# Audio tower on one core: the last groups' gates and expert layers in another order on five engines

## What was changed

On TensorE the gate transposes, spreads, biases and last layers of groups G-3 and G-2 are cut up by expert pair and placed between the layers of group G-1. Group G-1's router logits stand ahead of its expert layers, and its pairs are taken in the order 0, 2, 1 with pair 1's second layer last. Both `keep_clock` calls behind the loop are gone. The gate transposes of the last three groups write ring[1] and not zb[0]; group G-1's first layers use the OM banks where OB stood, and its second layers OM and ZB where OB and OM stood. A `weighted_read` semaphore for pairs 0 and 1, and `biases_in_psum`, let `weigh` and `gate_t_copy` wait for less. ScalarE and VectorE follow the same order: `make_gate(G-2)` stands ahead of `a_add(G-1)`, `o_add(G-3)` and `weigh(G-2, 2)` stand inside the router arithmetic of G-1, and `h2_relu(G-1, 1)` stands behind the last `gate_t_copy`.

```diff
--- before.py
+++ after.py
@@ -159,6 +159,7 @@
         o_ps = banks[:, OB:OB + 2, 0:2 * D]
         QS_BANKS = (ring, om)
         H1_BANKS = (RING, OB, ZB)
+        LAST_H1_BANKS = (RING, OM, ZB)
 
         def gate_columns(part):
 
@@ -207,18 +208,26 @@
         h1_made = [sem(f"h1_made{e}") for e in range(EP)]
         h2_in_psum = [sem(f"h2_in_psum{e}") for e in range(EP)]
         h2_made = [sem(f"h2_made{e}") for e in range(EP)]
-        gt_in_psum, gt_copied, o_in_psum, o_added = (
-            sem(n) for n in ("gt_in_psum", "gt_copied", "o_in_psum", "o_added"))
+        gt_in_psum, gt_copied, biases_in_psum, o_in_psum, o_added = (
+            sem(n) for n in ("gt_in_psum", "gt_copied", "biases_in_psum", "o_in_psum", "o_added"))
         gate_in_psum = [sem(f"gate_in_psum{e}") for e in range(EP)]
         h2_weighted = [sem(f"h2_weighted{e}") for e in range(EP)]
+        weighted_read = [sem(f"weighted_read{e}") for e in range(EP - 1)]
 
         H2_BANKS = (ring, ob, om)
+        LAST_H2_BANKS = (ring, om, zb)
 
         def h_bank(k):
             return zb[0] if k < G - 1 else ring[0]
 
-        def h2_place(e, side):
-            return H2_BANKS[e][side], slice(0, NH)
+        def gt_bank(k):
+            return zb[0] if k < G - 3 else ring[1]
+
+        def h1_bank(k, e):
+            return (H1_BANKS if k < G - 1 else LAST_H1_BANKS)[e]
+
+        def h2_bank(k, e, side):
+            return (H2_BANKS if k < G - 1 else LAST_H2_BANKS)[e][side][:, 0:NH]
 
         REST_LOADED = 16 * 26
 
@@ -473,7 +482,7 @@
                 act.wait_ge(h1_in_psum[e], k + 1)
                 if k:
                     act.wait_ge(h2_in_psum[e], k)
-                eng.activation(h1[:, e, :, :], halves_of(H1_BANKS[e]), ACT.Relu,
+                eng.activation(h1[:, e, :, :], halves_of(h1_bank(k, e)), ACT.Relu,
                                bias=b1_sb[:, e:e + 1]).then_inc(h1_made[e], 1)
 
             def l_exp(k):
@@ -489,16 +498,15 @@
                 if k >= 2:
                     act.wait_ge(h2_weighted[e], k - 1)
                 for side in range(2):
-                    bank, cols = h2_place(e, side)
-                    done = eng.activation(h2[k % 2][:, 2 * e + side, :], bank[:, cols], ACT.Relu,
+                    done = eng.activation(h2[k % 2][:, 2 * e + side, :], h2_bank(k, e, side), ACT.Relu,
                                           bias=b2_sb[:, 2 * e + side:2 * e + side + 1])
                 done.then_inc(h2_made[e], 1)
 
             def gate_t_copy(k):
                 act.wait_ge(gt_in_psum, k + 1)
                 if k:
-                    act.wait_ge(o_in_psum, k)
-                eng.copy(gate_t[:, :, 0:ROWS + 1], zb[0][0:64, 0:256].rearrange("p (k c) -> p k c", k=2)[:, :, 0:ROWS + 1]
+                    act.wait_ge(biases_in_psum, k)
+                eng.copy(gate_t[:, :, 0:ROWS + 1], gt_bank(k)[0:64, 0:256].rearrange("p (k c) -> p k c", k=2)[:, :, 0:ROWS + 1]
                          ).then_inc(gt_copied, 1)
 
             act.wait_ge(rows_in_psum, 1)
@@ -566,24 +574,24 @@
             h1_relu(G - 2, 1)
             h2_relu(G - 2, 0)
             h2_relu(G - 2, 1)
+            probs_exp(G - 2)
             z_copy(G - 1, 2)
             z_copy(G - 1, 3)
             h2_relu(G - 2, 2)
-            probs_exp(G - 2)
             gate_t_copy(G - 3)
             a_square(G - 1)
             gate_t_copy(G - 2)
             h_feat_copy(G - 1)
             rh_relu(G - 1)
+            l_exp(G - 1)
             h1_relu(G - 1, 0)
+            h1_relu(G - 1, 2)
+            probs_exp(G - 1)
+            h2_relu(G - 1, 0)
             h1_relu(G - 1, 1)
-            l_exp(G - 1)
-            h1_relu(G - 1, 2)
-            h2_relu(G - 1, 0)
-            h2_relu(G - 1, 1)
-            probs_exp(G - 1)
             h2_relu(G - 1, 2)
             gate_t_copy(G - 1)
+            h2_relu(G - 1, 1)
 
         @block.vector
         def _(dve):
@@ -754,10 +762,12 @@
             def weigh(k, e):
                 dve.wait_ge(h2_made[e], k + 1)
                 dve.wait_ge(gate_in_psum[e], k + 1)
-                if e == 0 and k:
+                if k == 0:
+                    dve.wait_ge(cleared, 7)
+                elif e == EP - 1:
                     dve.wait_ge(o_in_psum, k)
-                elif e == 0:
-                    dve.wait_ge(cleared, 7)
+                else:
+                    dve.wait_ge(weighted_read[e], k)
                 eng.tensor_tensor(h2w[:, 2 * e:2 * e + 2, :, 0:T].rearrange("p e c t -> p (e c) t"),
                                   gate_banks[e][:, 0:2 * GP * GW].rearrange("p (c t) -> p c t", t=GW)[:, :, 0:T],
                                   h2[k % 2][:, 2 * e:2 * e + 2, :].rearrange("p e (c t) -> p (e c) t", c=GP),
@@ -879,21 +889,22 @@
             compare(G - 2)
             pick(G - 2)
             invert_picked(G - 2)
+            make_gate(G - 2)
             a_add(G - 1)
             centre_a(G - 1)
             weigh(G - 3, 0)
             a_variance(G - 1)
             weigh(G - 3, 1)
-            make_gate(G - 2)
             weigh(G - 3, 2)
             normalise_a(G - 1)
-            o_add(G - 3)
-            for e in range(EP):
-                weigh(G - 2, e)
+            weigh(G - 2, 0)
+            weigh(G - 2, 1)
             add_logits(G - 1)
             centre_logits(G - 1)
+            o_add(G - 3)
             make_probs(G - 1)
             compare(G - 1)
+            weigh(G - 2, 2)
             pick(G - 1)
             invert_picked(G - 1)
             make_gate(G - 1)
@@ -1067,7 +1078,16 @@
 
             def h1_products(k, e):
                 pe.wait_ge(h_feat_made, k + 1)
-                if e == 0 and k < G - 1:
+                if k == G - 1:
+                    if e == 0:
+                        pe.wait_ge(gt_copied, k)
+                    elif e == 1:
+                        pe.wait_ge(l_added, k + 1)
+                        pe.wait_ge(h2_weighted[2], k)
+                    else:
+                        pe.wait_ge(h2_weighted[0], k)
+                        pe.wait_ge(h2_weighted[1], k)
+                elif e == 0:
                     pe.wait_ge(qs_copied[0][0], k + 2)
                     pe.wait_ge(qs_copied[0][1], k + 2)
                 elif e == 1:
@@ -1076,15 +1096,12 @@
                         pe.wait_ge(o_added, k - 1)
                     if k == G - 2:
                         pe.wait_ge(l_added, k + 1)
-                elif e == 2 and k == G - 1:
-                    pe.wait_ge(h2_weighted[0], k)
-                    pe.wait_ge(h2_weighted[1], k)
                 elif e == 2 and k >= 2:
                     pe.wait_ge(h2_weighted[0], k - 1)
                     pe.wait_ge(h2_weighted[1], k - 1)
                 for par in range(2):
                     for half in range(2):
-                        done = mm(banks[top(par), H1_BANKS[e] + half, 0:NH], w1_w[top(half), e, 64 * par:64 * par + 64],
+                        done = mm(banks[top(par), h1_bank(k, e) + half, 0:NH], w1_w[top(half), e, 64 * par:64 * par + 64],
                                   h_feat[top(half)].rearrange("p k c t -> p (k c t)"), start=True, stop=True)
                 done.then_inc(h1_in_psum[e], 1)
 
@@ -1093,26 +1110,24 @@
                 if e == 2 and k < G - 1:
                     pe.wait_ge(om_masked[2], k + 2)
                     pe.wait_ge(om_masked[3], k + 2)
-                elif e == 2:
-                    pe.wait_ge(h2_weighted[2], k)
-                    pe.wait_ge(l_added, k + 1)
                 for half in range(2):
                     for side in range(2):
-                        bank, cols = h2_place(e, side)
-                        done = mm(bank[top(half), cols], w2_w[top(side), e, :], h1[top(side), e, half, :],
+                        done = mm(h2_bank(k, e, side)[top(half)], w2_w[top(side), e, :], h1[top(side), e, half, :],
                                   start=True, stop=True)
                 done.then_inc(h2_in_psum[e], 1)
 
             def gate_transposes(k):
                 pe.wait_ge(gate_split, k + 1)
-                if k < G - 2:
+                if k < G - 3:
                     pe.wait_ge(z_copied[2], k + 3)
+                elif k == G - 3:
+                    pe.wait_ge(h2_made[0], k + 2)
                 elif k == G - 2:
-                    pe.wait_ge(h2_weighted[0], k)
+                    pe.wait_ge(gt_copied, k)
                 else:
-                    pe.wait_ge(h1_made[2], k + 1)
+                    pe.wait_ge(h2_made[0], k + 1)
                 for j in range(2):
-                    done = tr(zb[0][0:64, 128 * j:128 * j + ROWS + 1],
+                    done = tr(gt_bank(k)[0:64, 128 * j:128 * j + ROWS + 1],
                               gate_parts[0:ROWS + 1, j, :, :].rearrange("p r c -> p (r c)"),
                               ident[0:ROWS + 1, 0:ROWS + 1])
                 done.then_inc(gt_in_psum, 1)
@@ -1128,8 +1143,10 @@
                     pe.wait_ge(h2_made[2], k + 2)
```

(49 more changed lines are left out.)

## The computation

```python
h = layernorm(patches(x) @ W.T + b) * gamma + beta
s = layernorm(h)
h = h + attention(s, Q, E)             # 8 heads, causal mask, no softmax
f = layernorm(h)
rh = relu(f @ router_w1 + router_b1)
p = softmax(rh @ router_w2 + router_b2)            # 6 experts
top_w, top_i = top_k(p, 2); weights = softmax(top_w)
h1 = relu(f @ w1[e] + b1[e]); h2 = relu(h1 @ w2[e] + b2[e])
out = h + sum over the two picked experts of weight * (h2 @ w3[e] + b3[e])
```

## Baseline

| what | value |
|---|---|
| median of 3 runs | 154.79 us |
| the profiled execution's own time | 155.8 us |
| its span in the profile | 153.8 us |
| TensorE matmul busy | 127.5 us, 83% |
| TensorE weight loads busy | 107.2 us, 70% |
| VectorE busy | 101.8 us, 66% |
| ScalarE busy | 74.6 us, 48% |
| GpSimd busy | 48.8 us, 32% |
| chain that ended last, share on TensorE | 61% |
| chain that ended last, share on VectorE | 15% |

### Profiler output for the unedited kernel

One profiled execution on the slowest core, in us unless ns is written; L12 is line 12 of the kernel. 1 busy time (PEld: TensorE's weight loads), 2 busy tenths in 40 slices (PEclk: granted clock), 3 DMA queues, 4 the chain that ended last, 5 costly groups with the idle time before them and its releaser, 6 DMA issues.

```text
span 153.8 us, 7030 instructions
## 1 busy us (share of the span) xinstructions
PE 127.5 (83%) x2966; PEld 107.2 (70%) x2966; DVE 101.8 (66%) x315; ACT 74.6 (48%) x210; POOL 48.8 (32%) x73
## 2 busy tenths in 40 slices
PE   1889747956995699989999999999998997986970
PEld 0678644944793579867987789688767976964860
DVE  5564663159447686966797599759974978767440
ACT  0522512246655584559446853873585349318100
POOL 5643534055325341714180437134540200020000
PEclk9999995699999999999999999999999999999998
DMA  2631315100000000030003000100100010000001
GB/s 66 155 81 22 56 30 112 39 0 6 0 4 2 4 0 4 4 76 4 4 6 76 5 0 8 27 4 4 24 4 6 4 24 4 4 15 13 16 12 28
DMA packets 12228, 3.68 MB, mean 24 GB/s; under 512 B 9190, under 2 KB 12198, under 8 KB 12198
## 3 DMA queue, kind: packets, MB, share of 16 engines
q1 hardware_dynamic: 11440, 3.04, 9.6%
q10 hardware_dynamic: 758, 0.20, 0.6%
HBM read 2.50 MB, written 0.74 MB: 21 GB/s over the span
## 4 chain that ended last, share of the span: by engine, by line
PE 61%; DVE 15%; issue 8%; ACT 7%; POOL 4%; ACTq 1%; DMA 1%; DVEq 0%; POOLq 0%
PE banks L1030 9%; PE banks L1015 8%; PE banks L995 7%; PE banks L947 7%; PE banks L1161 6%; PE banks L977 4%; PE banks L1102 4%; DVE omega L664 3%; DVE h2w L761 3%; PE banks L911 3%; PE banks L1134 3%; POOL st L333 3%; PE banks L930 3%; DVE st L604 2%; ACT h L493 2%
## 5 line engine op out<-in xcount | busy, mean ns | idle before, releaser
L333 POOL TENSOR_TENSOR st<-st,minus_half 109x4 f32<-109x4 f32 x24 | 24.2, 1016 | 63.9 <-DVE st L604 63.9
L1030 PE MATMUL banks<-e_t,z_t 128*64 128x65 f32 (+1 forms) x512 | 19.1, 228 | 0.4
L664 DVE TENSOR_TENSOR omega<-banks,causal 109x360 f32<-109x360 f32 x32 | 15.5, 527 | 5.9 <-PE banks L995 5.9
L995 PE MATMUL banks<-qs,s_feat 64*45 64x180 f32 (+1 forms) x256 | 13.3, 322 | 7.0 <-DVE omega L664 4.9
L1030 PEld LDWEIGHTS banks<-e_t,z_t 128*64 128x64 f32 (+1 forms) x512 | 17.4, 134 | 2.1 <-issue 2.1
L493 ACT ACTIVATE h<-banks,b_sb 128x180 f32<-128x180 f32 x48 | 16.9, 439 | 2.5 <-PE banks L1102 2.4
L447 ACT COPY z_t<-banks 128x360 f32<-128x360 f32 x32 | 13.4, 482 | 8.5 <-PE banks L1015 8.5
L1161 PE MATMUL banks<-w_w,h2w 64*64 64x64 f32 (+1 forms) x768 | 15.3, 220 | 0.9 <-DVE h2w L761 0.5
L1015 PE MATMUL banks<-omega,s 45*64 45x180 f32 x256 | 14.6, 345 | 1.5 <-ACT z_t L447 1.0
L995 PEld LDWEIGHTS banks<-qs,s_feat 64*64 64x64 f32 (+1 forms) x256 | 8.3, 124 | 10.7 <-DVE omega L664 6.7
L476 ACT ACTIVATE h<-banks,b_sb 128x360 f32<-128x360 f32 x24 | 11.9, 558 | 7.2 <-PE banks L1087 7.1
(11 more groups left out here) (115 smaller groups left out, 227.4 us busy)
## 6 DMA issues: line engine op xcount, KB each, us to landing
xin<-in_x_dram SPq DMA_DIRECT2D x16, 64.0 KB
out_dram<-hbuf SPq DMA_DIRECT2D x16, 45.0 KB, 1.8
w_w<-in_L_ffn_expert_w_dram SPq DMA_DIRECT2D x5, 96.0 KB
xin<-in_x_dram SPq DMA_DIRECT2D x16, 28.0 KB
q_w<-in_L_attn_Q_dram SPq DMA_DIRECT2D x2, 128.0 KB, 2.9
e_raw<-in_L_attn_E_dram ACTq DMA_DIRECT2D x1, 128.0 KB, 2.9
b_raw<-in_L_ffn_expert_b_dram SPq DMA_DIRECT2D x8, 1.5 KB
tokw_raw<-in_L_tok_W_dram ACTq DMA_DIRECT2D x1, 64.0 KB, 2.3
```

Of the source, the lines that this page charges most:

```text
L333: eng.tensor_tensor(st[0:ROWS, 1, :], st[0:ROWS, 0, :], minus_half[0:ROWS, :], ALU.pow).then_inc(done, 1)
L664: eng.tensor_tensor(omega[0:ROWS, u, par].rearrange("p k h t -> p (k h t)"), om[par][0:ROWS, 0:N], causal[0:ROWS, :], ALU.mult).then_inc(o ...
L995: done = mm(om[par][clip_rows(side), NH * j:NH * (j + 1)], s_feat[top(par), slot, 0:WIDTH[side]], qs[top(par), 2 * p + side, :, :].rearran ...
L1030: done = mm(yb[clip_rows(side), (D + 1) * p:(D + 1) * (p + 1)], z_t[:, i, :, :].rearrange("p c t -> p (c t)")[:, first:first + WIDTH[side] ...
```

## On the chip

The edit saved 3.4% of the run time.

The changed kernel took 151.18 us in the median of 4 runs (149.41 to 153.69), the kernel before 154.89 us beside it (154.13 to 155.98). Every execution of the changed kernel is under every one of the kernel before, and the medians are 3.7 us (2.4%) apart. The ratio is 0.9658 with a 95% interval of 0.9554 to 0.9762, so it is faster by 3.4%, or 5.3 us of 154.89 (3.7 to 6.9 by the interval). That ratio sets the two fastest executions of the changed kernel (149.41 and 149.95 us) against all four of the kernel before, and leaves out the two slow ones (152.41 and 153.69 us), so 5.3 us is the upper end of the gain and not its middle.

The account below looks back on a forecast made before the run. Behind the loop, one chain of short steps of group G-1 was taken to bound the kernel, no engine full. Terms 1.0 + 1.9 - 0.3 = 2.6 us off, lowered to 2.4 for unseen waits, gave 152.4 us, range 151.4 to 153.7.

Parts of the forecast that it names:

- the gate's way to SBUF: From the end of the last gate's parts to its copy's start: 2.27 us falls to about 0.4, 1.9 us less.
- Early router logits: Group G-1's router behind the loop: logits on VectorE 1.7 us earlier, so the last gate is ready about 1.0 us earlier.
- what VectorE gives back: An addition and a weighing now inside G-1's router arithmetic on VectorE: about 0.7 us of the earlier logits lost.
- Pair 1's relu behind the copy: Between the gate's copy and the last layers' end: pair 1's relu follows the copy, its spread waits, perhaps 0.3 us longer.
- the rival: Without filler the granted clock falls before the last gate; 3 us of spreads, biases, last layers take twice as long: 155.2 us.
- waits in program order: In-order waits the prediction could not see, behind the loop: they eat a little, taking the gain from 2.6 to 2.4 us.

## Looking back

### Why the kernel became faster, and where the prediction fell short

The main cause is a shorter chain behind the loop. At a full clock, the stretch from ScalarE's first copy of the last group's attention products, ahead of all that the change moves, to the end of the last addition fell from 22.7 us to 19.7 us, by 3.0 us, in the profiles: the last group's gate is ready 1.2 us earlier, as its router logits stand ahead of its expert layers, and the gate's way to SBUF is 1.8 us shorter, without six filler matmuls and with pair 2's layer out of the way. The 19.7 us are from the changed order with one filler matmul (a product that nobody reads) on either side of the last gate transposes; as the change stands its profile has 20.8 us, since the clock falls in the last layers. The medians are 3.7 us apart (154.89 and 151.18 us). The 5.3 us that belong to the ratio set its two fastest executions, 149.41 and 149.95 us, against all four of the kernel before.

**Early router logits: right in the reason, and what VectorE gives back was set too high.** The prediction took the last group's logits 1.7 us earlier and gave back 0.7 us on VectorE, so a gate 1.0 us earlier. In the profiles they came 1.54 us earlier, 0.31 us was given back, and the gate's parts ended 1.23 us earlier. One run shows that this is paid out in full: with the router logits alone put behind the first layers of two expert pairs again, in a changed kernel with filler in the first turn and around the last transposes, the end came 1.15 us later by the profile and the time went from 149.93 to 151.14 us.

**The gate's way to SBUF: right in size, not wholly in its reason.** Predicted was 1.9 us less between the gate's parts and the start of their copy, with the 1.60 us of six filler matmuls as the main part. The profiles give 0.47 us after against 2.27 us before, so 1.80 us. But the filler was not the only thing there. With it alone deleted from the old order, ScalarE came to the copy only behind the relu of pair 2, 0.38 us after the transposes had ended, in a profile whose clock had fallen just before. The deletion was worth about 0.6 us in executions at nearly full clock, taken on two chips, and 1.0 us at most by the rows; the medians, at unlike clocks, are 1.5 us apart. What is left of the 1.8 us is put down to the reordering, which takes pair 2's layer and its relu off the last gate's way; this is by subtraction, and no run has the new order with the filler kept. The Trainium skill, "TensorE: Matmul & The Clock Gate", section "Architectural detail: the array is 16× 32×32, not 1× 128×128", has ScalarE's and VectorE's queues as strictly first in, first out. The copy that stood behind the relu agrees.

**Pair 1's relu behind the copy: mis-sized, little.** It was taken to cost 0.3 us. With the clock at 1.00, the way from the start of the copy to the end of the last layers took 3.23 us against 3.17 us before, so 0.06 us.

**The clock behind the loop: the rival came, at a third of its size.** The prediction held that the clock might fall without the filler and cost 3 us, and thought little of it, since TensorE had been busy only 0.58 of 2.00 us before and kept its clock. (Its 155.2 us go by a gain of 2.6 us; by its own 2.4 they are 155.4.) The clock did fall, in the profile of the changed kernel and in that with filler in the first turn alone, but only about when the last layers began, and cost 1.1 us in them (2.70 against 1.61 us). With one filler matmul on each side of the last transposes it stayed at 1.00 to the end of the last layers in all three profiles taken, and the layers took 1.61 us. With early filler alone the four executions had mean clocks of 0.981 to 0.988, and with the two matmuls added all five had 0.997 or more. Yet the medians are only 0.2 us apart (150.09 and 149.93 us, on two chips), and why not 1.1 us is open.

**The steps that failed: the terms given back, and a base taken as steady.** The prediction took 2.4 us off 154.79 us and said 152.4 us, with 151.4 as its low end; measured was 151.18, 1.2 us under. About half of that is in its sum. It gave back too much, by 0.4 us on VectorE (0.7 against 0.31), by 0.2 us for pair 1's relu (0.3 against 0.06) and by 0.2 us for waits in program order that it could not see and that the chain does not show. It took off too much by 0.3 us, in the logits and the gate's way. So its chain was 0.6 us short, 2.4 against 3.0 us at a full clock, and 3.0 us off would have been 151.8 us, within its range.

The other half is no term of the sum: the kernel's time was taken as steady but for the change. Between 22.7 and 29.5 us of the old profile TensorE runs at 0.50, the lower of its two levels, after it had stood idle for 1.7 us; with filler that held the clock there, the first group's attention output came 2.4 us earlier. Such falls come in some executions and not in others. Fourteen executions of the old kernel have spans from 150.6 us at a mean clock of 0.996 to 156.6 us at 0.942, and five of the changed one from 147.5 us at 0.998 to 150.6 us at 0.977. Its four times fall in two groups, 149.4 to 150.0 and 152.4 to 153.7 us, and the median of 151.18 us stands between them, so how far it lies from the forecast is in part luck. Where the clock hardly fell the two kernels are 3.1 to 3.6 us apart, and with filler in the first turn of both the medians are 153.4 and 150.09 us, so 3.3 us. The Trainium skill, "TensorE: Matmul & The Clock Gate", section "What's actually happening", says that activity releases the throttle and that the hardware's window runs free of the kernel, so that the point of the rise differs from run to run. The point of the fall in the first turn differed too, 22.7 and 25.1 us in two profiles of the same code.

What this does not settle is how the measured difference divides, as the clocks of the old kernel's four executions were not recorded. That they had more of the clock's falls than the two fastest of the changed kernel is inferred from the spans above, not seen.

### What to carry to other kernels

In the drain of a software pipeline, find the one chain of small steps and move work that is ready anyway to behind each of its steps; the 1.2 us put ahead of the logits in one run came back as 1.2 us at the end. Before a filler is deleted or credited, read on the other engines what becomes ready while it runs: here a relu hid under it, and the deletion alone brought some 0.6 to 1.0 us of the filler's 1.60. Read the granted clock over the whole kernel and for each execution before a measured time is used as a base.

### What the runs showed of the hardware

- The clock fell without any long idle time: in the changed kernel TensorE had no gap over 0.43 us in the 3 us ahead of the fall at 144.5 us, though it was busy only 0.38 of 1.00 us between 142 and 143.
- The same gap was followed by a fall or not: in the old order TensorE stands idle for 1.5 us ahead of the last layers of G-2. In two profiles with the six filler matmuls behind that place (the gap ends at 142.07 and 139.54 us) the clock stayed at 1.00. In the one without them the gap ended at 139.47 us and the clock fell at 139.9 us, ahead of the place where the filler would stand, so its absence is not the cause.
- The clock of one program on one core went with its span: 150.6 us at 0.996 and 156.6 us at 0.942, 6.0 us or 4% between executions of the same kernel.
- Eleven filler matmuls in the first turn kept the clock at 1.00 through the loop in four profiles of five; in the fifth it fell at 32.0 us all the same, and the last group's first copy of attention products came 0.9 us later than in the kernel that is the same up to there (125.16 and 124.25 us).
- From the last addition to the end of the span the last stores took between 2.9 and 3.9 us in eight profiles, with the same two transfers (2.93 and 3.88 us are the ends), so 1 us of a span's difference can lie there.
